# Attention output projection from repacked heads: three products a token tile for four, in the outer layers' first three batches

## The diff under test

In the first and the third layer, for batches 0 to 2, GpSimd stores each divided group (128 rows of 512) to DRAM. When all four are there, GpSimd loads them into three chunks, of values 0 to 7, 8 to 15 and 16 to 18 of all 16 heads: 128, 128 and 48 rows. The padding stays behind, and w_proj is loaded a second time in the same order of rows. A token tile then takes three products. The first two of the four projections move from beats 23 and 28 to 27 and 30, and the vector work behind them with them. Batch 3 and the middle layer are as before. ScalarE's next sums into a tile oT now wait for the store that reads it, not for the projection.

```diff
+DENSE = ((0, 8), (8, 8), (16, 3))
-for t, k in enumerate((24, 31, 36, 41) if l == 1 else (23, 28, 33, 39))]
+for t, k in enumerate((24, 31, 36, 41) if l == 1 else (27, 30, 33, 39))]
...
+def packed_unit(l, u):
+    return (B - 1) * (l // 2) + u
...
+        o_dense = at(A_QK, NC3 * N).rearrange("p (c n) -> p c n", c=NC3)
+        w_dense = at(A_QK + NC3 * N * 4, NC3 * C).rearrange("p (c n) -> p c n", c=NC3)
...
             def unit_group(l, u, g, more, shift):
+                if l != 1 and u == 1 and g == 0:
+                    sp.dma_start(w_dense, dram[LAYERS[l] + "_w_dense"]).then_inc(s_wdense, 16)
...
             def divide_sums(i):
                 nc.gpsimd.tensor_tensor(oT[i % OS], oT[i % OS], rb[i % 2], ALU.mult).then_inc(o_ready, 1)
+                (l, u), g = divmod(i // NG, B), i % NG
+                if l != 1 and u < B - 1:
+                    k = packed_unit(l, u)
+                    pool.wait_ge(o_ready, i + 1)
+                    if k >= 2:
+                        pool.wait_ge(s_dense, 16 * NC3 * (k - 1))
+                    nc.gpsimd.dma_start(o_rows[k % 2][G * g:G * (g + 1)].rearrange("h d n -> (h d) n"), oT[i % OS]).then_inc(s_orow, 16)
+
+            def pack_heads(l, u):
+                k = packed_unit(l, u)
+                pool.wait_ge(s_orow, 16 * NG * (k + 1))
+                if k:
+                    wait_read(pool, *((l, "P", u - 1, TB - 1) if u else (0, "P", B - 2, TB - 1)))
+                for c, (d, n) in enumerate(DENSE):
+                    nc.gpsimd.dma_start(o_dense[0:NH * n, c, :], o_rows[k % 2][:, d:d + n, :]).then_inc(s_dense, 16)
...
             def plain_unit(l, u):
                 if more:
-                    for c in range(4):
+                    for c in range(2):
+                        lower_parts(l, u + 1, c)
+                if u:
+                    pack_heads(l, u - 1)
+                if more:
+                    for c in range(2, 4):
                         lower_parts(l, u + 1, c)
...
             def keep_sums(i):
                 if i >= OS:
                     l, u = divmod((i - OS) // NG, B)
-                    filled(act, l, "P", u, TB - 1)
+                    if l != 1 and u < B - 1:
+                        act.wait_ge(s_orow, 16 * (NG * packed_unit(l, u) + (i - OS) % NG + 1))
+                    else:
+                        filled(act, l, "P", u, TB - 1)
...
-                    if u and b in (25, 30, 35, 41):
-                        gate_projected(l, u - 1, (25, 30, 35, 41).index(b))
-                    if u and b in (28, 32, 37, 44):
-                        new_row_sums(l, u - 1, (28, 32, 37, 44).index(b))
+                    if u and b in (29, 32, 35, 41):
+                        gate_projected(l, u - 1, (29, 32, 35, 41).index(b))
+                    if u and b in (31, 34, 37, 44):
+                        new_row_sums(l, u - 1, (31, 34, 37, 44).index(b))
...
             def project(l, u, t):
-                pe.wait_ge(o_ready, NG * (B * l + u + 1))
-                for g in range(NG):
-                    o = oT[(NG * (B * l + u) + g) % OS]
-                    last = mmul(bank[:, 0:C], o[:, t * P:(t + 1) * P], w_proj[:, g, :], start=(g == 0), stop=(g == NG - 1))
+                if l != 1 and u < B - 1:
+                    pe.wait_ge(s_dense, 16 * NC3 * (packed_unit(l, u) + 1))
+                    pe.wait_ge(s_wdense, 16 * (packed_unit(l, 0) // (B - 1) + 1))
+                    for c, (_, n) in enumerate(DENSE):
+                        last = mmul(bank[:, 0:C], o_dense[0:NH * n, c, t * P:(t + 1) * P], w_dense[0:NH * n, c, :],
+                                    start=(c == 0), stop=(c == NC3 - 1))
+                else:
...
-                    if u and b in (23, 28, 33, 39):
-                        project(l, u - 1, (23, 28, 33, 39).index(b))
+                    if u and b in (27, 30, 33, 39):
+                        project(l, u - 1, (27, 30, 33, 39).index(b))
```

More of the change, by code:

```diff
@@ L146, in unit_jobs @@
     if u:
-        at += [(k, ("P", u - 1, t)) for t, k in enumerate((24, 31, 36, 41) if l == 1 else (23, 28, 33, 39))]
+        at += [(k, ("P", u - 1, t)) for t, k in enumerate((24, 31, 36, 41) if l == 1 else (27, 30, 33, 39))]
         at += [(k, ("T2", u - 1, c)) for c, k in enumerate((52, 53, 54) if l == 1 else (50, 51, 52))]
@@ L377, in build @@
         parts_of = {w: [nc.dram_tensor(f"{w}_parts{i}", [C, 6, N], BF16, kind="Internal").ap() for i in range(2)] for w in "qk"}
+        o_rows = [nc.dram_tensor(f"head_rows{i}", [NH, HP, N], F32, kind="Internal").ap() for i in range(2)]
         den = [nc.dram_tensor(f"inverse_sums{i}", [G, N], F32, kind="Internal").ap() for i in range(2)]
@@ L453, in build @@
         o_ready = sem("heads_ready")
+        s_orow = sem("head_rows_stored")
+        s_dense = sem("head_rows_packed")
+        s_wdense = sem("dense_projection_loaded")
         x1_ready = sem("x_after_attention")
@@ L1996, in project @@
                 pe.wait_ge(s_wproj, 16 * (l + 1))
-                pe.wait_ge(o_ready, NG * (B * l + u + 1))
-                for g in range(NG):
-                    o = oT[(NG * (B * l + u) + g) % OS]
-                    last = mmul(bank[:, 0:C], o[:, t * P:(t + 1) * P], w_proj[:, g, :], start=(g == 0), stop=(g == NG - 1))
+                if l != 1 and u < B - 1:
[5 more added lines that the diff above has]
+                else:
+                    pe.wait_ge(o_ready, NG * (B * l + u + 1))
+                    for g in range(NG):
+                        o = oT[(NG * (B * l + u) + g) % OS]
+                        last = mmul(bank[:, 0:C], o[:, t * P:(t + 1) * P], w_proj[:, g, :], start=(g == 0), stop=(g == NG - 1))
                 last.then_inc(bank_filled(l, "P", u, t), 1)
@@ L2391, in lay_out @@
         out[n + "_w_proj"] = np.ascontiguousarray(pad.transpose(1, 2, 0, 3).reshape(P, NG, C))
+        dense = np.zeros((P, NC3, C), np.float32)
+        for c, (d, k) in enumerate(DENSE):
+            dense[0:NH * k, c] = pad.reshape(NH, HP, C)[:, d:d + k].reshape(NH * k, C)
+        out[n + "_w_dense"] = dense
         packed = np.zeros((ne, P, W1_W), np.float32)
```

## The program it belongs to

```python
attn = softmax(einsum('bhqd,bhkd->bhqk', q, k) * hd ** (-0.5), axis=-1)
o = einsum('bhqk,bhkd->bhqd', attn, v).transpose(0, 2, 1, 3).reshape(B, N, C)
o = o @ w_proj + b_proj
x = x + g_msa[:, None, :] * o
```

## Baseline

| | |
|---|---|
| time, median of 3 | 2206.32 us (2200.33 to 2215.7) |
| profiled execution | 2204.96 us, span 2203.1 us |
| granted TensorE clock, mean | 0.961 |
| busy: TensorE, VectorE, ScalarE, GpSimd | 92%, 51%, 32%, 14% |
| matmul records of the projection, all layers (L2000) | 384, mean 414 ns, 104.1 us busy |
| GpSimd's divisions (L796) | 48, mean 1273 ns |
| stores of the parts of q and k, to landing | 3.0 to 3.7 us median |
| DMA queue of the data | 142.62 MB, 21.9% of 16 engines |

### One profiled run, no edit

The page is one execution under the profiler, slowest core; times in us unless marked ns, Lnnn a source line. Parts: engine busy times, 40 slices in busy tenths (PEclk is TensorE's granted clock), DMA queues, the critical chain, the costliest instruction groups (busy, mean ns, idle before and its releaser), DMA issues.

```text
span 2203.1 us, 27243 instructions
## 1 busy us (share of the span) xinstructions
PE 2019.0 (92%) x9818; PEld 985.3 (45%) x9818; DVE 1125.1 (51%) x3339; ACT 706.0 (32%) x1244; POOL 302.3 (14%) x385
## 2 busy tenths in 40 slices
PE   5899999999999999999867878899999899899999
PEld 2233343555555656555533333333556224333555
DVE  2676665236666756532346656573212576665201
ACT  1354556221111111111113544465121355556121
POOL 2112111100000000000032132211110012121100
PEclk8899999999999999999978999899999899999999
DMA  7234341311200100100031232331221044341000
GB/s 209 71 106 145 95 121 43 95 60 33 74 2 2 53 0 1 37 6 1 1 108 54 76 120 71 115 103 31 75 78 35 23 129 126 109 126 44 19 11 22
DMA packets 140500, 144.94 MB, mean 66 GB/s; under 512 B 23071, under 2 KB 125571, under 8 KB 139599
## 3 DMA queue, kind: packets, MB, share of 16 engines
q1 hardware_dynamic: 139647, 142.62, 21.9%
q10 hardware_dynamic: 720, 0.59, 0.1%
HBM read 96.77 MB, written 45.31 MB: 64 GB/s over the span
## 4 chain that ended last, share of the span: by engine, by line
PE 75%; DVE 9%; issue 6%; DMA 4%; ACT 2%; POOL 2%; SPq 1%; ACTq 0%; DVEq 0%; POOLq 0%
PE ps L2217 18%; PE ps L2184 16%; PE ps L1990 6%; PE ps L1966 6%; PE ps L1975 5%; PE ps L2000 4%; DVE mx L1144 4%; PE ps L2191 3%; PE ps L1908 3%; PE ps L1882 2%; DMA q_parts<-arena 2%; DMA arena<-arena 1%; PE ps L1860 1%; PE ps L1912 1%; PE ps L1857 1%
## 5 line engine op out<-in xcount | busy, mean ns | idle before, releaser
L1144 DVE TENSOR_REDUCE mx<-ps 128x1 f32<-128x512 f32 x768 | 502.7, 683 | 299.1 <-PE ps L1966 296.4
L987 ACT ACTIVATE arena<-ps 128x512 f32<-128x512 f32 x768 | 430.4, 600 | 452.5 <-PE ps L1975 449.9
L1966 PE MATMUL ps<-arena 108*128 108x512 bf16 x768 | 308.9, 406 | 52.5 <-DVE mx L1144 37.0
L1975 PE MATMUL ps<-arena 111*128 111x512 bf16 x768 | 299.1, 396 | 23.9 <-DMA arena<-arena 10.0
L2217 PE MATMUL ps<-w_a,arena 128*128 128x288 f32 x1152 | 288.1, 408 | 0.2 <-PE ps L1860 0.2
L2184 PE MATMUL ps<-h2T,w_a 128*128 128x512 f32 x576 | 264.0, 600 | 2.8 <-issue 2.3
L2217 PEld LDWEIGHTS ps<-w_a,arena 128*128 128x128 f32 x1152 | 215.9, 190 | 66.4 <-issue 9.5
L1990 PE MATMUL ps<-arena 128*32 128x512 f32 x1536 | 213.2, 628 | 2.1 <-ACT arena L987 2.1
L1057 ACT ACTIVATE arena<-ps,w_a 128x512 f32<-128x512 f32 x144 | 88.3, 688 | 354.3 <-PE ps L2191 354.2
L1975 PEld LDWEIGHTS ps<-arena 111*128 111x128 bf16 x768 | 74.7, 99 | 240.1 <-ACT arena L987 119.2
L1966 PEld LDWEIGHTS ps<-arena 108*128 108x128 bf16 x768 | 75.5, 99 | 201.4 <-DVE mx L1144 151.7
(11 more groups left out here) (216 smaller groups left out, 1871.0 us busy)
## 6 DMA issues: line engine op xcount, KB each, us to landing
arena<-k_parts SPq DMA_DIRECT2D x48, 432.0 KB
arena<-q_parts SPq DMA_DIRECT2D x48, 432.0 KB
arena<-inverse_sums SPq DMA_DIRECT2D x48, 256.0 KB
q_parts<-arena SPq DMA_DIRECT2D x24, 384.0 KB, 3.0
k_parts<-arena SPq DMA_DIRECT2D x24, 384.0 KB, 3.5
q_parts<-arena SPq DMA_DIRECT2D x24, 256.0 KB, 3.7
k_parts<-arena SPq DMA_DIRECT2D x24, 256.0 KB, 3.7
arena<-in_w_skew SPq DMA_DIRECT2D x8, 576.0 KB, 4.6
```

What stands on the lines that cost most here:

```text
L987: nc.scalar.activation(pT[:, step % 2, j * N:(j + 1) * N], ps[:, k % 3, :], ACT.Exp, scale=SCALE).then_inc(exp_done, 1)
L1144: v.tensor_reduce(m[:, t * G + j:t * G + j + 1], psM[:, k % 2, :], AX_X, ALU.max).then_inc(max_done, 1)
L1966: mmul(psM[:, k % 2, :], qT[n % RING][0:KM, j, t * P:(t + 1) * P], kT[n % RING][0:KM, j, :], start=True, stop=True).then_inc(max_mm, 1)
L1975: mmul(ps[:, k % 3, :], kT[n % RING][0:KS, j, kb * P:(kb + 1) * P], qT[n % RING][0:KS, j, :], start=True, stop=True).then_inc(s_mm, 1)
```

## On the chip

New time over old: 1.0142, so slower.

The change makes the kernel slower: 2238.92 us (2236.82 to 2247.04) against 2209.82 us, a ratio of 1.0142 (95% interval 1.0128 to 1.0156). The two medians differ by 29.1 us; the ratio by itself would make it some 31. The profiled execution has a span of 2236.3 us (before 2203.1), a mean granted clock of 0.958 (0.961) and 9770 matmul records for 9818: the 48 records of 24 products are gone.

What follows compares the result with a forecast made beforehand. The prediction took TensorE to set the pace where the change acts: 2206 us, less 11 us for removed products, plus 3 us for loads beside the parts' stores, gives 2198 us, 2187 to 2214 in 8 of 10 cases.

Steps and rivals of the forecast that it cites:

- TensorE sets the pace, so work taken off it shows nearly in full: First attention stage: TensorE's matmuls waited only 7.6 and 4.6 us of some 350, so removed work shows unless new waits arise.
- The path of the heads: Divided heads stored at about 172, loaded by about 184, ahead of the products at 190: the new path should not stop TensorE.
- The price of the loads beside the parts' stores: GpSimd's new loads fall where splits await stores of q's parts: half a microsecond for each of six batches, 3 us.
- strongest way to the other side: Loads delay the parts' stores 3 to 4 us a batch, stopping ScalarE, then TensorE: about 2216 us; no separate chance given.
- The saving: Projection of 12 token tiles in each of two layers: 24 products fewer at 0.55 us, 13.3 us, about 11 us showing.

## Afterwards

### Why the prediction was wrong

The prediction was 2198 us, 2187 to 2214, a little faster; measured is 2238.9 us, 1.42% slower (1.28 to 1.56%).

**Main cause.** The kernel became slower because two waits were laid on TensorE's path, each by a part of the change that adds no work to it, and they outweigh the products saved. Moving two projected tiles a batch four and two beats later, alone, took the kernel from 2207.3 to 2225.6 us. Storing and loading the heads, alone, with old products and old beats, took it to 2222.9 us. Going from before to after part by part, the moved beats gave +18.4 us, three products for four -7.7 (of which the trace gives 4.6 to the products themselves), the stores +5.5 and the loads +15.5. Of these the second and third rest on runs whose intervals overlap; the first and the last stand clear. The last also has the products read the packed heads, which no run took by itself.

**"TensorE sets the pace, so work taken off it shows nearly in full."** This is the step that failed, and with it the sum, which had no term at all for moving two tiles a batch. It was read from small waits, 12 us of some 350, and the 3.2 us that the same list had for the split of the row maxima were not counted. But a wait is small also where other work covers it. At beat 23 the first projected tile ran for 2.2 us while VectorE finished the maxima and split them, which the transposes at beat 25 need. With the tile at beat 27 TensorE waited there: in the first such batch it was busy 3.81 us of 6, and over the next 6 us the mean granted clock was 0.52 for 1.00. Four wasted products put back at beat 23 brought busy time (5.76 of 6) and clock (1.00) back, and some 12 us of added work (24 products at 0.49 us) left the time at 2226.5 us for 2225.6. So in sum the filler was worth what it takes, though not batch by batch: beats 14 to 33 shrank from 34.6 and 33.4 us to 31.4 in the first layer, where the clock had fallen without it, and grew from 30.8 to 31.4 in the third, where it hadn't. The other 5 or 6 us of the move agree with crowding: 1.3 us in each of four batches, since tiles at 27, 30 and 33 leave VectorE less time to free a bank.

**The path of the heads: the store goes out at 172, the loads are in by 184, ahead of the products at 190.** Nearly right: TensorE awaited the packed heads for 1.3 us in one batch and 0.4 in another.

**The price of the loads beside the parts' stores: half a microsecond for each of six batches, 3 us.** Right mechanism, wrong size. ScalarE's wait for the store of q's first part grew from 0.43 to 0.47 us to 2.09 to 2.57 us, in four batches; in batch 3 no part is stored. The store was issued as early as before and landed 4.6 to 5.0 us after its issue instead of 2.9. Everything in step with ScalarE followed: the exponentials, the scores, VectorE's freeing of a bank, and the clock. With the transfers alone beats 14 to 33 of those batches grew by 3.4 to 4.0 us each, some 15 in all. Loads issued behind the fourth split took the wait back to 0.43 to 0.47 us and those beats back to 28.1 us, though the kernel still took 2217.8 us. The prediction's strongest way to the other side was this very chain, priced at 3.5 us for each of six batches and 2216 us in all. That price was near what was measured in four; what was missing is the move's 18 us.

**The saving: a product is 0.55 us, 24 of them are 13.3 us, and 11 of those show.** Mis-sized. The 0.55 us came from a tile of 2.21 us from first start to last end; but the next instruction starts 1.94 us after an undisturbed tile's first, so a product is 0.49 us of TensorE's time. A tile of three products takes 1.75 us where four take 1.94, 0.19 us saved, 4.6 us for 24 tiles. The third product has 48 rows, and its weight load waits 0.39 us where loads of 128 rows follow each other without a gap. The Trainium skill, page "TensorEngine Tiling (Array Packing)", section "Key Properties", says that a change of tiling mode drains TensorE. The 0.39 us before and behind the 48 rows would agree, if those rows run in another mode than 128 and 111, between which the load waits 0.06 us; no run here varied the rows of the third product, so that stays open.

**A part of the hole is a coincidence on a port.** The last step of the maxima's split takes VectorE 0.17 us, and up to 1.17 us where GpSimd's subtraction began first: at 187.32 against 187.33 us with the moved beats. Where both began at the same time to within 0.01 us, as before and with the wasted products, it took 0.17 or 0.18. In that batch it is 1 us of the 1.77 that TensorE waited. The Trainium skill, page "SBUF — State Buffer", section "SBUF: two separate sides", tells of a port pair of VectorE and GpSimd that one of them holds for a whole instruction while the other waits; the trace agrees, as the two end 0.03 us apart. Steps over 0.5 us were one of 48 before, six after and four with the moved beats; in batches 1 and 2 of the first and the third layer they were none, four and two. With the moved beats those two are the first layer's, in which the clock fell and beats 14 to 33 took 6.5 and 5.3 us more than before; in the third layer's, without such a step, they took 2.7 more. But with three products for four the clock fell in the first layer though the step took 0.17 or 0.18 us (beats 14 to 33 took 31.8 and 31.9 us), so the slow step adds to the loss and isn't needed for it; how much of the 18 us hangs on it is not shown.

### What to carry to other kernels

Small waits on the busiest engine don't say that it alone sets the pace: before a piece of its work is moved or removed, look at what the other engines finish meanwhile and who needs it next; here a 2.2 us tile was nearly free where it stood, and its place worth more than the products saved. A wait that is on the list, however small, is where to look first. Traffic added beside a store or load that an engine awaits in order costs that wait on every engine in step with it, whatever the mean DMA share says (22% here), so look at the share in that stretch (0.55 before, 0.70 after) and try the new transfer behind it, which here cured this wait but not the whole cost. Fewer products of uneven rows are not cheaper in proportion: three with 48 rows in the last took 1.75 us where four took 1.94.

### What the hardware showed that was not expected

- A hole in TensorE's work can cost twice, when the low clock comes behind it. With the moved beats alone it did so behind idle times of 2.2 and 2.4 us in four beats (then 18 records in 6.00 us at a mean granted clock of 0.52, for 34 at 1.00) and not behind 1.4 us; with three products it did behind 1.4 us in two batches and not in the other two. What decides it is not shown.
- Weight loads of 48 rows behind ones of 128 waited 0.39 us, and the 111 rows behind them as long, against no gap between loads of 128 rows and 0.06 us from 128 to 111.
- A VectorE step of 16 values a lane took 1.17 us for 0.17 because a GpSimd instruction had begun 10 ns earlier.
- 608 KB of loads issued by GpSimd 0.4 to 1 us ahead of a store of SyncE made the store land in 4.6 to 5.2 us for 2.9, and ScalarE wait some 2 us longer; the same bytes issued 10 us later left that store at 2.9.
